# A graph layer with 16 experts on one core: an earlier place for the W_self halves, and expert rows placed by DMA instead of by products

## The chip, the cores and the metric

The kernel runs on one core of a Trainium2 chip. The metric is the device time of one execution in microseconds. Besides three timed runs there is one profiled execution, from which every row below comes.

## The reference, cut to what matters

```python
xn = layernorm(x)                                     # x: 625 x 512 float32
x = x + gnn(xn) + mix(xn)
x = x + ffn(layernorm(x))

def gnn(x):   # 10625 edges, 3 relations, 3 node types
    xr = einsum('nd,rde->rne', x, W_rel)
    agg = segment_sum(xr[edge_type, src] + b_rel[edge_type], dst)
    h_self = einsum('nd,tde->tne', x, W_self)[node_type, arange(625)] + b_self[node_type]
    return relu(h_self + agg)

def mix(x):   # 8 heads of 64: linear attention with relu, weights Wqkv and Wproj
    ...

def ffn(x):   # 16 experts of 512 x 512, room for int(1.2 * 625 / 16) = 46 rows each
    probs = softmax(x @ switch_w.T + switch_b)
    routes, route_probs = argmax(probs), max(probs)
    pos = rank of the row among the rows of its expert
    buf = zeros(16, 46, 512).at[routes, pos].set(x)
    y = einsum('ecd,efd->ecf', buf, expert_w) + expert_b[:, None, :]
    out = where(pos < 46, y[routes, min(pos, 45)], x) * route_probs
```

## The kernel before, in words

**Tiles and precision.** The 625 rows are 5 tiles of 125 (`NT`, `T`), the 512 columns 4 chunks of 128 (`KC`). A float32 product is made of float16 products: each operand is split in a high half and a low half (what is left of 256 times the value), and high times high, low times high and high times low are added up. ScalarE (ACT) writes the high half, VectorE (DVE) the low half from the same source and the high one.

**One list sets the order.** `TASKS` (lines 241 to 297) is written out by hand. TensorE (PE), ACT and DVE each walk it once and issue for every task what is theirs, so the list is the queue of all three. GpSimd (POOL) and SyncE (SP) have programs of their own. Tasks that the change touches or the prediction names:

- `("turn", m, kc)`: PE transposes four 128x128 blocks of a weight matrix from its stage into one bank (`turn`, line 740), ACT writes the high half (line 990) and DVE the low one (`turned_low`, line 1106). e0 to e15 are the experts. The banks for all transposed things (`tbank`) are a ring of three: the fourth use waits until the first has been emptied.
- `("direct", m, h)`: a half of a matrix that needs no transpose (W_rel r0 to r2, W_self s0 to s2); ACT (line 1017) and DVE (line 1259) split it straight from its stage. `S` is the list of the six for W_self.
- `("mm", m, t)` and `("self", j)`: 12 products of 512 columns each (line 752). The self products run on rows sorted by node type; job j's matrix is read from a table, so `("self", 0)` waits for all six W_self halves and its engine then reads the job number. `JOBS` is 7.
- `("win", w)`: the edges are counted into 20 windows of the adjacency by 5 products (line 764) of one-hots: `onehot_h`, which DVE makes in `("oh", w)` (line 1246, five instructions), and `onehot_l`, the row one-hots, which POOL makes (line 654, five instructions a window), but for every fourth window (w % 4 == 3), where DVE does it in one instruction (line 1358). `wins(a, b)` is the windows a to b-1, each with ("oh", w + 2). There are four buffers of row one-hots, so those of window w need window w-4's products done.
- `("xt", t)`, `("den", t)`, `("qt", t)`: transposes of the sorted rows; five linked DVE instructions (lines 1331 to 1336) that scale the queries; the transposes of these.
- `("ot", ...)`, `("y", t)`: the attention output. `("agg", t, part)`: the aggregation, 30 products a tile (line 921). It needs the 15 small bias-row DMAs (`s_brows`), which POOL issues (lines 691 to 696) behind the store and the gather of the self terms (lines 681 and 684).
- `("route", i)`: from the logits DVE makes the slot of each row, 48 for each expert, and its one-hot in `slot_of` (line 1435: 768 wide), then the indices in `slots`.
- `("dp", half, part, kc)`: the dispatch. Five products (line 954) of the rows (high or low part) with the slot one-hots bring the rows of eight experts, transposed, into one bank; ACT (line 1009) or DVE (line 1456) copies it to `bT`. Half 0 (experts 0 to 7) runs ahead of the experts; the 8 tasks of half 1 lie between: one ahead of expert 0, one in each of experts 0 to 6.
- `("ex", e, kc)`: two products (line 968) for one chunk of expert e. Behind an expert's fourth chunk ACT (line 1081) and DVE (line 1472) take the result out; behind each odd expert DVE scales the pair by a column of `owner` (line 1480), and POOL adds it to the output by an indirect DMA (line 728). The experts carry the turns of later ones: experts 1 and 2 those of e9, two each, 3 and 4 those of e10, and so on up to 13 and 14.
- `("base", t)`: two DVE instructions a tile (lines 1460, 1464). Tiles 0 and 1 come behind expert 0, 2 and 3 behind expert 1, 4 behind expert 2.

**The owner table.** Which row a slot holds goes through DRAM: POOL waits for the slots (`s_slot`), gathers the expert biases (line 711, five indirect DMAs), scatters the owners (line 716, five), waits for them, loads the table (line 721) and waits for that. DVE waits for the table (`s_own`) at expert 1, ahead of line 1480.

**SyncE.** SP loads the matrices in the order of `MATS` into three stages, each load released when the stage's last turn is in its bank. Behind the last turn of e10 it first waits for all `base` tiles, stores the output rows (line 542), and then loads e13.

Of the kernel before, what the change touches and what calls it, by code (L numbers as in the profile page):

```python
# [5 lines left out]
def gps_layer_kernel(  # L6
# [30 lines left out]
    ALU = mybir.AluOpType  # L37
# [47 lines left out]
    with ctx:  # L85
# [3 lines left out]
        def sem(name):  # L89
# [18 lines left out]
        slot_of = early[:, 0:NT * EX * CS // 2].bitcast(F16).rearrange("p (t s) -> p t s", t=NT)  # L108
# [14 lines left out]
            .rearrange("p (k e c) -> p k e c", k=KC, e=EX)  # L123
        attn = sb("attn", [P, HP, P], F32)
# [20 lines left out]
        NL = 4  # L145
        onehot_l = sb("onehot_l", [P, NL, J, P], F16)
# [45 lines left out]
        sorted_y = nc.dram_tensor("sorted_y_scratch", (N, D), F32, kind="Internal").ap()  # L192
        owner_dram = nc.dram_tensor("owner_scratch", (NBT * P, 2), F32, kind="Internal").ap()
# [37 lines left out]
        def wins(a, b):  # L231
# [22 lines left out]
        TASKS += [("ot", 0), E0[0], ("ot", 1), E0[1], ("ot", 2), ("ot", 3), ("ot", HP), *wins(17, 18), E0[2],  # L254
                  ("y", 0), E0[3], *wins(18, 19), ("y", 1), E1[0], *wins(19, 20), ("y", 2), E1[1], ("order",), ("sw",),
                  ("y", 3), E1[2], E1[3], ("y", 4)]
# [82 lines left out]
        for task in TASKS:  # L339
# [3 lines left out]
            elif kind in ("x", "xt"):  # L343
                tr.add(task, "AD")
# [103 lines left out]
        s_slot = sem("slots_ready")  # L448
# [58 lines left out]
        def window_bank(b):  # L507

            return abank[b][:, 0:HW]
# [45 lines left out]
        def _(pool):  # L555
# [91 lines left out]
            def row_onehots(w):  # L647

                if w % NL == NL - 1:
                    return  # L650
# [856 lines left out]
```

## Time and profile before

| | |
|---|---|
| timed runs | 313.62, 315.30, 317.59 us; median 315.3 |
| the profiled execution, its own time | 315.39 us |
| its span, first to last instruction | 313.6 us |
| busy in the span | PE 276.4, DVE 220.9, POOL 149.9, ACT 124.2 us |
| mean granted clock of PE | 0.957 |
| moved by DMA | 38.18 MB, 122 GB/s over the span |

Times in the rows are from the start of the span. The span and the execution's own time differ by 1.8 us. Half clock shows as 0.5 in the column of the granted clock.

### The profile page before, as it was taken

Reading aid. Unit: us, or ns where it says so; the run is one execution under the profiler, and the core shown is the slowest. Engines: PE = TensorE matmul, PEld = TensorE weight load, DVE = VectorE, ACT = ScalarE, POOL = GpSimd, SP = SyncE. Lnnn points to the kernel's source line nnn. Section 1 sums busy time; section 2 is a strip of 40 time slices with the busy share of each in tenths; the row PEclk is TensorE's granted clock in tenths of the full one; section 3 lists DMA queues with packets and bytes.
Section 4 is the critical chain, followed back from the end, with each engine's and each line's share of the span. In section 5 each row is a group of like instructions: output and inputs, shape, how many; then the busy total and the mean of one; then the engine's idle time right before and its main releaser. Section 6 shows DMA issues by size and latency. Waiting matters only on the chain.

```text
span 313.6 us, 4581 instructions
## 1 busy us (share of the span) xinstructions
PE 276.4 (88%) x1484; PEld 161.6 (52%) x1484; DVE 220.9 (70%) x533; ACT 124.2 (40%) x214; POOL 149.9 (48%) x204
## 2 busy tenths in 40 slices
PE   0689998999999997599999999999968986999960
PEld 0445556554444554244465556666545554677730
DVE  3845676784999999657795448767978458668860
ACT  1343310534353467034272233433263343566640
POOL 8923590397999999548417900000102740034311
PEclk9999999999999999599999999999995899899995
DMA  6982403159914033500056445333133724298211
GB/s 182 331 162 89 135 11 138 40 164 236 282 29 137 2 96 105 206 0 3 1 163 203 106 133 147 121 136 111 44 119 134 222 75 135 67 298 228 42 19 18
DMA packets 20294, 38.18 MB, mean 122 GB/s; under 512 B 3372, under 2 KB 3530, under 8 KB 20273
## 3 DMA queue, kind: packets, MB, share of 16 engines
q1 hardware_dynamic: 15200, 29.83, 30.2%
q0 software_dynamic: 5072, 8.09, 10.6%
q8 instruction: 12, 0.20, 0.3%
q14 instruction: 10, 0.07, 0.1%
HBM read 33.14 MB, written 5.81 MB: 124 GB/s over the span
## 4 chain that ended last, share of the span: by engine, by line
PE 70%; DVE 12%; POOL 7%; issue 4%; DMA 2%; ACT 2%; POOLq 1%; ACTq 0%
PE mbank L752 28%; PE tbank L740 11%; PE mbank L921 10%; PE mbank L968 7%; PE abank L764 5%; PE mbank L883 4%; DVE early L1246 2%; DVE wlo L1259 2%; PE mbank L838 1%; DMA owner_scratch<-token,slots 1%; DVE xlo L1106 1%; PE tbank L954 1%; POOL owner_scratch L716 1%; PE mbank L866 1%; DMA owner<-owner_scratch 1%
## 5 line engine op out<-in xcount | busy, mean ns | idle before, releaser
L740 PE MATMUL tbank<-ident,stage 128*128 128x128 f32 x320 | 50.9, 288 | 14.9 <-DMA stage<-in_L_mix_Wqkv_dram 10.0
L752 PE MATMUL mbank<-whi,xhi 128*128 128x512 f16 (+1 forms) x148 | 57.4, 388 | 5.8 <-issue 5.2
L654 POOL TENSOR_SCALAR onehot_l<-iota_s,wkeys 128x125 f16<-128x125 f16 x75 | 55.5, 755 | 9.9 <-PE abank L764 9.8
L752 PE MATMUL mbank<-wlo,xhi 128*128 128x512 f16 (+1 forms) x148 | 57.4, 388 | 0.0
L752 PE MATMUL mbank<-whi,xlo 128*128 128x512 f16 (+1 forms) x148 | 57.3, 387 | 0.0
L740 PEld LDWEIGHTS tbank<-ident,stage 128*128 128x128 f32 x320 | 41.7, 149 | 28.7 <-issue 17.2
L990 ACT ACTIVATE whi<-tbank 128x512 f16<-128x512 f32 x44 | 26.1, 597 | 41.5 <-PE tbank L740 41.5
L1246 DVE TENSOR_SCALAR early<-iota_s,wkeys 128x480 f16<-128x480 f16 x100 | 34.3, 406 | 6.2 <-PE abank L764 6.1
L1106 DVE SCALAR_TENSOR_TENSOR wlo<-tbank,whi 128x512 f16<-128x512 f32 x44 | 29.2, 685 | 9.5 <-ACT whi L990 9.3
L921 PE MATMUL mbank<-xr,at_sb 126*128 126x512 f16 (+1 forms) x150 | 35.7, 379 | 0.0
L728 POOL DMA_INDIRECT out_dram<-early,owner x8 | 11.8, 1477 | 36.8 <-DVE early L1480 36.2
L752 PEld LDWEIGHTS mbank<-whi,xhi 128*128 128x128 f16 (+1 forms) x148 | 14.7, 100 | 22.5 <-issue 6.8
L752 PEld LDWEIGHTS mbank<-whi,xlo 128*128 128x128 f16 (+1 forms) x148 | 14.7, 99 | 18.2 <-issue 1.5
L764 PE MATMUL abank<-early,onehot_l 128*128 128x480 f16 x100 | 23.5, 366 | 0.0
L752 PEld LDWEIGHTS mbank<-wlo,xhi 128*128 128x128 f16 (+1 forms) x148 | 14.7, 99 | 16.2 <-issue 1.4
L708 POOL MEMSET at_sb<- 32x1024 f16 x1 | 0.9, 946 | 45.8 <-PE mbank L921 45.8
L921 PEld LDWEIGHTS mbank<-xr,at_sb 126*128 126x128 f16 (+1 forms) x150 | 14.6, 99 | 13.3
L1472 DVE SCALAR_TENSOR_TENSOR early<-mbank,early 48x512 f32<-48x512 f32 x16 | 10.9, 683 | 12.7 <-ACT early L1081 11.7
L954 PE MATMUL tbank<-early 125*128 125x384 f16 x80 | 18.2, 378 | 0.8 <-issue 0.6
L1031 ACT ACTIVATE xr<-mbank 125x512 f16<-125x512 f32 x15 | 9.0, 597 | 24.4 <-PE mbank L752 24.3
L1106 DVE SCALAR_TENSOR_TENSOR xlo<-tbank,xhi 128x500 f16<-128x500 f32 (+1 forms) x18 | 12.0, 676 | 8.0 <-ACT xhi L993 7.7
L1106 DVE SCALAR_TENSOR_TENSOR early<-tbank,early 128x512 f16<-128x512 f32 x20 | 13.3, 683 | 5.7 <-ACT early L990 5.5
(246 smaller groups left out, 467.9 us busy)
## 6 DMA issues: line engine op xcount, KB each, us to landing
stage<-in_L_ffn_expert_w_dram SPq DMA_DIRECT2D x16, 1024.0 KB, 5.3
stage<-in_L_gnn_W_rel_dram SPq DMA_DIRECT2D x3, 1024.0 KB, 5.8
stage<-in_L_gnn_W_self_dram SPq DMA_DIRECT2D x3, 1024.0 KB, 6.1
stage<-in_L_mix_Wqkv_dram SPq DMA_DIRECT2D x2, 1024.0 KB, 13.5
x_sb<-in_x_dram SPq DMA_DIRECT2D x5, 224.0 KB
xs<-sorted_x_scratch POOLq DMA_DIRECT2D x1, 1120.0 KB, 9.0
sorted_y_scratch<-xs POOLq DMA_DIRECT2D x1, 1120.0 KB, 5.6
out_dram<-x_sb SPq DMA_DIRECT2D x1, 1120.0 KB
```

Of the source, the lines that this page charges most:

```text
L654: last = nc.gpsimd.tensor_scalar(onehot_l[:, w % NL, j, 0:T], iota_s[:, 0:T], wkeys[:, w, 0, j:j + 1], None, ALU.is_equal)
L728: pool.indirect_dma_start(out, bass.IndirectOffsetOnAxis(ap=owner[0:HALF + CS, i, 0:1].bitcast(U32), axis=0), yexp[0:HALF + CS, i % NY, :] ...
L740: last = nc.tensor.transpose(tr.bank(task)[:, i, 0:n], chunk, ident[0:n, 0:n])
L752: last = nc.tensor.matmul(bank, lhs, rhs[:, kc, :], start=first, stop=(kc == KC - 1 and n == 2))
L764: last = nc.tensor.matmul(window_bank(b), onehot_l[:, l, j, :], onehot_h[:, o, j, :], start=(first and j == 0), stop=(final and j == J - 1 ...
L883: last = nc.tensor.matmul(mr.bank(task)[:], oT[:, part, g, cols], w[:, g, :], start=(g == 0 and n == 0), stop=(g == HP - 1 and n == 2))
L921: last = nc.tensor.matmul(mr.bank(u)[:], at_sb[0:held, n, t * P:(t + 1) * P], xr[0:held, part, n, :], start=(n == 0 and part == 0), stop=( ...
L954: last = nc.tensor.matmul(slots_in(task), xf[0:T, part, t, kc * P:(kc + 1) * P], slot_of[0:T, t, half * EH * CS:(half + 1) * EH * CS], sta ...
L968: last = nc.tensor.matmul(mr.bank(u)[0:HALF + CS, :], bT[:, i, e, 0:HALF + CS], w[:, i, :], start=(i == 0 and n == 0), stop=(i == KC - 1 a ...
L990: ins = nc.scalar.activation(hi_of(task[1])[:, :, i * P:(i + 1) * P], bank[:], ACT.Copy, scale=WS)
L1106: V.scalar_tensor_tensor(out=low, in0=tr.bank(task)[:, :, 0:low.shape[2]], scalar=scale, in1=high, op0=ALU.mult, op1=ALU.subtract).then_in ...
L1246: last = V.tensor_scalar(onehot_h[:, o, j, :], iota_s[:, 0:HW], float(shift), codes[:, j], ALU.add, ALU.is_equal)
```

## The change

It does five things.

1. `S[0]` to `S[5]` (the W_self halves) move ahead in the list by one or two tasks' groups each. Each window from window 9 on, `DEN[2]`, `QT[2]` and the later ones move back, so that fewer of them stand before `("self", 0)`.
2. DVE makes the row one-hots of windows 3, 7 and 11 only (`HELPED`); POOL also makes those of windows 15 and 19.
3. The slot one-hots are 384 wide, for experts 0 to 7.
4. The eight tasks `("dp", 1, ...)` go, and with them 40 products. In their place POOL stores zeros to the upper half of a scratch in DRAM, ahead of time. Behind the load of the owner table it scatters all rows (five indirect DMAs of up to 125 rows of 2 KB) to their slots there. In expert 4, behind its two turns, ACT waits for these scatters and issues four loads of 128 rows (256 KB each), one for each pair of experts.
5. `("gx", i)` transposes the rows of one pair like a turn: four transposes on PE, the high half by ACT (128 x 384), the low half by DVE in two instructions. They stand in experts 4, 6, 8 and 10, `("gx", 4)` in expert 4 itself behind `("gload",)`. Experts 8, 10, 12 and 14 wait for theirs.

With `weave`, expert 4 runs as: ex(4,0), the last two turns of e10, ex(4,1), gload, ex(4,2), gx 4, ex(4,3). The text writes ex(4,1) for `("ex", 4, 1)`.

```diff
-        slot_of = early[:, 0:NT * EX * CS // 2].bitcast(F16).rearrange("p (t s) -> p t s", t=NT)
+        slot_of = early[:, 0:NT * EH * CS // 2].bitcast(F16).rearrange("p (t s) -> p t s", t=NT)
+        zeros = sb("zeros", [P, D], F32)
...
+        xg = [early[:, 1024 + i * D:1024 + (i + 1) * D] for i in range(3)] + [xr_all[:, -2 * D:].bitcast(F32)]
...
+        HELPED = (3, 7, 11)
...
-                  R2[1], ("mm", "r1", 2), QT[1], *wins(2, 3), ("mm", "r1", 3), DEN[2], *wins(3, 4), ("mm", "r1", 4),
-                  *wins(4, 5), QT[2]]
+                  R2[1], ("mm", "r1", 2), QT[1], *wins(2, 3), ("mm", "r1", 3), S[0], *wins(3, 4), ("mm", "r1", 4),
+                  S[1], *wins(4, 5)]
...
-        TASKS += [("mm", "r2", 0), S[0], *wins(5, 6), ("mm", "r2", 1), XT[0], S[1], *wins(6, 7), ("mm", "r2", 2), XT[1],
-                  S[2], *wins(7, 8), ("mm", "r2", 3), XT[2], S[3], *wins(8, 9), ("mm", "r2", 4), XT[3], S[4], S[5],
-                  *wins(9, 10), XT[4]]
+        TASKS += [("mm", "r2", 0), S[2], *wins(5, 6), ("mm", "r2", 1), XT[0], S[3], *wins(6, 7), ("mm", "r2", 2), XT[1],
+                  S[4], *wins(7, 8), ("mm", "r2", 3), XT[2], S[5], *wins(8, 9), ("mm", "r2", 4), XT[3], XT[4]]
         JOBS = NT + NTY - 1
-        LATE = {1: [DEN[3]], 3: [DEN[4], QT[3]], 5: [QT[4]]}
+        LATE = {0: [DEN[2]], 2: [DEN[3], QT[2]], 4: [DEN[4], QT[3]], 6: [QT[4]]}
         for j in range(JOBS):
-            TASKS += [("self", j), *wins(10 + j, 11 + j), *LATE.get(j, [])]
+            TASKS += [("self", j), *wins(9 + j, 10 + j), *LATE.get(j, [])]
...
+        GX = {4: [("gload",), ("gx", NBT // 2)], 6: [("gx", NBT // 2 + 1)], 8: [("gx", NBT // 2 + 2)],
+              10: [("gx", NBT // 2 + 3)]}
         TASKS += dispatch(0)[0:2] + E8[2:3] + dispatch(0)[2:4] + E8[3:4] + dispatch(0)[4:]
-        beside = dispatch(1)
-        TASKS += beside[0:1]
...
-            other = other + beside[e + 1:e + 2]
+            other = other + GX.get(e, [])
...
+            link(nc.gpsimd.memset(zeros[:], 0.0))
+            pool.dma_start(slot_dram[NBT // 2 * P:].rearrange("(i p) d -> p i d", p=P),
+                           zeros[:].unsqueeze(1).to_broadcast([P, NBT // 2, D])).then_inc(s_zero, 16)
...
             pool.dma_start(owner[:], owner_dram.rearrange("(i p) c -> p i c", p=P)).then_inc(s_own, 16)
+            pool.wait_ge(s_zero, 16)
+            for t in range(NT):
+                pool.indirect_dma_start(slot_dram, bass.IndirectOffsetOnAxis(ap=slots[:, 0, t:t + 1].bitcast(U32), axis=0),
+                                        xs[:, t, :], None, bounds_check=NBT * P - 1, oob_is_err=False)\
+                    .then_inc(s_rows, 16)
...
+                elif kind == "gx":
+                    pe.wait_ge(s_xg[i - NBT // 2], 16)
+                    turn(task, row_chunks(xg[i - NBT // 2]))
...
+                if kind == "gload":
+                    act.wait_ge(s_rows, 16 * NT)
+                    for n in range(NBT // 2):
+                        rows = slice((NBT // 2 + n) * P, (NBT // 2 + n + 1) * P)
+                        act.dma_start(xg[n], slot_dram[rows, :]).then_inc(s_xg[n], 16)
...
+                    elif kind == "gx":
+                        ins = nc.scalar.activation(routed(0, i), gathered(task), ACT.Copy, scale=WS)
...
+                elif kind == "gx":
+                    tr.wait_act(dve, task)
+                    for h in range(2):
+                        last = V.scalar_tensor_tensor(out=routed(1, i)[:, :, h, :], in0=gathered(task)[:, :, h, :], scalar=WS,
+                                                      in1=routed(0, i)[:, :, h, :], op0=ALU.mult, op1=ALU.subtract)
+                    last.then_inc(tr.dve, 1)
```

## Rows read from the trace of the kernel before

**Rows 1.** The windows: stretch, length, busy us (instructions) by engine, clock, DMA share, GB/s

```profile
120.00:128.90 8.90, 3.75 (x22) 2.12 (x20) 8.90 (x15) 4.27 (x7) 8.90 (x11) 0.85 0.34 120
128.90:133.50 4.60, 4.56 (x12) 1.73 (x13) 1.74 (x5) 0.00 (x0) 0.76 (x2) 0.56 0.63 228
262.00:265.20 3.20, 0.13 (x2) 0.04 (x1) 3.13 (x6) 0.40 (x1) 0.00 (x0) 1.00 0.80 310
265.20:269.40 4.20, 4.20 (x18) 2.78 (x19) 3.64 (x6) 1.19 (x2) 0.00 (x0) 0.61 0.00 0
275.00:280.00 5.00, 5.00 (x32) 3.42 (x31) 3.73 (x6) 3.00 (x7) 0.75 (x1) 1.00 0.99 303
```

**Rows 2.** The timeline of PE at the first self product: start, us, what, idle before

```profile
128.94 0.60 PE L752 MATMUL mbank<-whi,xhi 128*128 x1 [5.19 <-issue]
```

**Rows 3.** The timeline of DVE, 99 to 131 us

```profile
99.82 0.68 DVE L1331 TENSOR_TENSOR early<-early 125x512 f32<-125x512 f32 x1
...
102.46 1.79 DVE L1246 TENSOR_SCALAR early<-iota_s,wkeys 128x480 f16<-128x480 f16 x5
...
125.26 2.46 DVE L1259 SCALAR_TENSOR_TENSOR wlo<-stage,whi 128x1024 f16<-128x1024 f32 x2
127.65 0.89 DVE L1358 TENSOR_TENSOR onehot_l<-iota_s,wkeys 128x625 f16<-128x625 f16 x1
...
129.97 0.67 DVE L1106 SCALAR_TENSOR_TENSOR xlo<-tbank,xhi 128x500 f16<-128x500 f32 x1
```

**Rows 4.** The chain that ended last, in order of time: start, us, what

```profile
133.68 1.01 PE abank L764 x5
...
153.56 2.59 PE mbank L752 x12
...
181.86 1.30 PE mbank L921 x6
183.16 0.44 PE tbank L740 x4
...
275.62 0.81 PE tbank L954 x5
```

**Rows 5.** The timeline of POOL, 145 to 262 us

```profile
145.59 7.32 POOL L654 TENSOR_SCALAR onehot_l<-iota_s,wkeys 128x125 f16<-128x125 f16 x10 [0.50 <-PE abank L764]
157.78 1.49 POOL L681 DMA_DIRECT2D sorted_y_scratch<-xs  x2 [4.87 <-DVE xs L1275]
...
177.66 1.44 POOL L696 DMA_DIRECT2D at_sb<-brow  x3
...
258.23 0.94 POOL L721 DMA_DIRECT2D owner<-owner_scratch  x1 [4.09 <-DMA owner_scratch<-token,slots]
```

**Rows 6.** The timeline of DVE, 238 to 262 us

```profile
238.05 1.08 DVE L1435 TENSOR_SCALAR early<-iota_s,rt 125x768 f16<-125x768 f16 x3
...
250.14 0.56 DVE L1456 CAST at_sb<-tbank 128x384 f16<-128x384 f32 x1 [1.10 <-PE tbank L954]
...
261.06 0.49 DVE L1480 TENSOR_SCALAR early<-early,owner 112x512 f32<-112x512 f32 x1 [1.38 <-DMA owner<-owner_scratch]
```

**Rows 7.** The timeline of PE, 250 to 273 us

```profile
250.80 0.39 PE L968 MATMUL mbank<-whi,at_sb 128*112 128x512 f16 x1
...
265.19 0.63 PE L740 MATMUL tbank<-ident,stage 128*128 128x128 f32 x4 [3.07 <-DVE wlo L1106]
...
267.77 1.81 PE L954 MATMUL tbank<-early 125*128 125x384 f16 x5
...
272.04 0.98 PE L954 MATMUL tbank<-early 125*128 125x384 f16 x5
```

**Rows 8.** The tile sorted_x_scratch: ns min/median/max of its DMA instructions, and their landing

```profile
L636 POOL DMA_INDIRECT sorted_x_scratch<-xs,rank x5: 977/1100/2548, 59.6 to 65.1; - x5
...
DMA to landing us min/median/max: 2.7/2.9/9.2
```

**Rows 9.** The timeline of SP's queue, 255 to 295 us

```profile
271.80 0.90 SPq L542 DMA_DIRECT2D out_dram<-x_sb  x2
```

More of the change, by code:

```diff
@@ L123, in gps_layer_kernel @@
             .rearrange("p (k e c) -> p k e c", k=KC, e=EX)
+        xr_all = xr[:].rearrange("p h t d -> p (h t d)")
+        xg = [early[:, 1024 + i * D:1024 + (i + 1) * D] for i in range(3)] + [xr_all[:, -2 * D:].bitcast(F32)]
         attn = sb("attn", [P, HP, P], F32)
@@ L192, in gps_layer_kernel @@
         sorted_y = nc.dram_tensor("sorted_y_scratch", (N, D), F32, kind="Internal").ap()
+        slot_dram = nc.dram_tensor("slot_scratch", (NBT * P, D), F32, kind="Internal").ap()
         owner_dram = nc.dram_tensor("owner_scratch", (NBT * P, 2), F32, kind="Internal").ap()
@@ L343, in gps_layer_kernel @@
             elif kind in ("x", "xt"):
+                tr.add(task, "AD")
+            elif kind == "gx":
                 tr.add(task, "AD")
@@ L448, in gps_layer_kernel @@
         s_slot = sem("slots_ready")
+        s_zero = sem("slot_rows_cleared")
+        s_rows = sem("rows_scattered")
+        s_xg = [sem(f"slot_rows_in{i}") for i in range(NBT // 2)]
         s_xhi = sem("tokens_hi")
@@ L509, in window_bank, with routed, gathered @@
             return abank[b][:, 0:HW]
+        def routed(part, i):
+            return bT[:, :, 2 * i:2 * i + 2, part * HALF:part * HALF + CS]
+        def gathered(task):
+            return tr.bank(task)[:].rearrange("p k (e c) -> p k e c", e=2)[:, :, :, 0:CS]
         def slots_in(task):
@@ L647, in row_onehots @@
             def row_onehots(w):
-                if w % NL == NL - 1:
+                if w in HELPED:
                     return
@@ L827, in _ @@
                     pe.wait_ge(s_oh, i + 1)
-                    pe.wait_ge(s_ohl, i + 1 - (i + 1) // NL)
+                    pe.wait_ge(s_ohl, sum(w not in HELPED for w in range(i + 1)))
                     window(i % 2, i % NL, i % 2, True, True).then_inc(s_ohf, 1)
@@ L960, in _ @@
                     if i == 0:
-                        if e % EH == 0:
+                        if e == 0:
                             for part in range(2):
-                                tr.wait_emptied(pe, ("dp", e // EH, part, KC - 1))
+                                tr.wait_emptied(pe, ("dp", 0, part, KC - 1))
+                        elif e >= EH and e % 2 == 0:
+                            tr.wait_emptied(pe, ("gx", e // 2))
                         wait_split(pe, f"e{e}")
@@ L979, in _ @@
                 kind, i = task[0], task[-1]
-                if kind in ("turn", "x", "xt", "qt", "sw", "lx"):
+                if kind == "gload":
[3 more added lines that the diff above has]
+                        act.dma_start(xg[n], slot_dram[rows, :]).then_inc(s_xg[n], 16)
+                if kind in ("turn", "x", "xt", "qt", "sw", "lx", "gx"):
                     if kind == "turn" and i == 0:
@@ L1356, in _ @@
                         dve.wait_ge(s_ohf, i - 1)
-                    if i % NL == NL - 1:
+                    if i in HELPED:
                         V.tensor_tensor(onehot_l[:, i % NL, :, 0:T], iota_s[:, 0:T].unsqueeze(1).to_broadcast([P, J, T]),
@@ L1397, in _ @@
                                     ALU.subtract, ALU.mult).then_inc(s_ln, 1)
+                elif kind == "gx":
+                    tr.wait_act(dve, task)
[3 more added lines that the diff above has]
+                    last.then_inc(tr.dve, 1)
                 elif kind == "xl":
```

8 lines of the change are left out of this document (4 added, 4 removed).

## The prediction

> **What bounds the kernel now.** I read the page's busy table first (TensorE busy 88% of the span), then the chain that ended last (70% of it TensorE), then the windows and timelines of the places where TensorE is idle. Two of them concern this change.
>
> The first is before the first self product. TensorE is busy 3.75 us in the 8.9 us from 120.0, VectorE and GpSimd all 8.9 [rows 1]; it waits 5.19 us and starts at 128.94 [rows 2]. VectorE works off its queue without a pause, and the last two low halves of W_self end at 127.72 (125.26 + 2.46) [rows 3]. Then TensorE runs 4.6 us at a granted clock of 0.56 [rows 1], so the first product group takes 4.7 us, to the window product at 133.68, where a full-speed one takes 2.59 [rows 4].
>
> The second is in the experts. VectorE stands at expert 1 until the owner table lands, 261.06 [rows 6]; TensorE waits 3.07 us for a low half behind it, until 265.19 [rows 7], and then has 4.2 us at clock 0.61 [rows 1]. From 269.4 to 300 TensorE has no idle time, and five products of the second dispatch half take 0.81 us there, four transposes 0.44 [rows 4].
>
> **Part 1, the order before the self products.** Before the first self product VectorE loses DEN[2] (from 99.82 to 102.46: 2.64 us) and the one-hots of window 11 with the helped row one-hot (127.65 to 129.97: 2.32 us) [rows 3]; QT[2] and window 9 go behind it too. The six low halves (2.46 us for two) stay, but all stand ahead of the one-hots of window 10. VectorE's queue ended at 130.6; less 2.64, 2.32 and some 0.45 us of waits around 107 us it ends at 125.2. Behind the last low half stay the one-hots of window 10, a low half of r2 and two of xt, 3.9 us, so it is done at 121.3. TensorE's own queue is done at 123.75 now (128.94 less 5.19), at 122.7 without window 9's 1.01 us [rows 2, 4]. Between the release and the first product stand 1.2 us now (127.72 to 128.94), partly to read the job number; I let 0.6 of it remain: start at 123.2. Gain 5.7 us; the clock stays up, which gives the group's 2.0 us back (4.6 less 2.59). At the end of the last self product, 156.15 now (153.56 + 2.59 [rows 4]), that makes 7.7 us; window 9's 1.01 us is paid later: 6.7.
>
> What is late next: GpSimd. It now makes the row one-hots of windows 15 and 19 too, five instructions of 3.1 to 3.7 us together (ten in 7.32) [rows 5]. Window 15's lie between window products 3.6 us apart. Window 19's need window 15's product, which comes right behind the last self product (148.4 + 1.0), so they run to 152.8. The store of the self terms, held until then, goes out at 157.78 now, and the last of the 15 bias-row transfers at 179.1 (21.3 us later), landing 1.5 to 2 us later (the owner load takes 1.9 from the end of its issue to 261.04) [rows 5, 6]. So the rows are in at about 175.6 to 176.5; TensorE, which starts aggregating at 181.86 now [rows 4], would be there at 175.1. I take 1.2 us of wait: **part 1 gains 5.5 us**. Bounds: 7 if the rows are in time, 3.5 if GpSimd is slower beside VectorE (3.7 a window and one more stall) or half of the old wait stays. The moved DEN and QT steps lie beside the self products: VectorE is busy 1.74 us of the first 4.6 us of that stretch [rows 1]; without that cover a DEN is 2.64 us.
>
> The zeros (a memset and a 1 MB store) are issued behind the bias rows, where GpSimd then has 46 us of idle time; cost nothing. Without that cover: some 1.5 us, like the two issues at 157.78 [rows 5].
>
> **Part 2, routing.** The three slot one-hots (125x768) of the last batch take 1.08 us [rows 6]; half as wide I take 0.65. They stand ahead of the slots on VectorE: the whole chain to the owner table comes **0.4 us earlier** (0 to 0.5).
>
> **Part 3, the second dispatch half.** Removed: 8 tasks of five products, 6.5 us of TensorE. Which of it was on the path? The first (before expert 0) covered VectorE's eviction of the first half's last bank (250.14 to 250.70); expert 0 starts at 250.80 [rows 6, 7] and would wait for that anyway: nothing. The next three (251, 255, 260 us) lie ahead of the wait for the owner table: without them TensorE is only earlier at that wait. The ring of three banks is now free of them, so it gets one turn further: with the tasks in order, it stalls at the second turn of e10 (which needs the bank of e9's third turn, evicted behind the owner wait), from about 260.2 to 265.05. After it: that turn, ex(3,2), ex(3,3), ex(4,0), two turns of e10, ex(4,1), ex(4,2), mostly at half clock, to 270.3. Before, the same point is 272.04, as the task at 267.77 took 1.6 us at half clock [rows 7]. Gain so far 1.7 us.
>
> Here stands the new wait. ACT issues the four loads behind its eviction of e10's last turn, and TensorE needs the first load two expert chunks (0.86 us) after that turn. Queued behind it in order are experts 4 to 15. The load is issued about 0.8 us after the turn, so the stall is nearly the load's own time from issue to landing. No load of 256 KB from HBM stands alone in this trace. From below: 2.8 us, as the 8 KB owner load takes from its issue at 258.23 to 261.04 [rows 5, 6]; at the rate of the weight load in 262 to 265.2 us (310 GB/s) [rows 1] another 0.85 would be 3.7, of which the issue part overlaps. From above: SP issues the 1.25 MB store of the output and e13's load at this very moment, since it is released by the same turn [rows 9]; behind all of the store (4.1 us at 303 GB/s [rows 1]) it is 7. I take 3.7, near the owner load, with the bytes at half or full rate. A stall like it (3.07 us at 262) lowered the clock, and the 4.2 us at 0.61 lost 1.65 us [rows 1, 7]; I charge 1.7.
>
> The Trainium skill, page "DMA: Bandwidth & Descriptors", section "Queues, rings and completion order", says that each DMA engine takes turns between the queue rows with work, and that SP and ACT have a row each. By that rule the load does not wait for the whole store, as the third rival has it. The same page's fixed cost of about 2.0 us plus bytes / 436 GB/s makes 2.6 us (an estimate by the page); by it the sum would be 1.1 us less.
>
> Do the rows arrive in time? The five scatters are issued behind the owner load: 259.5 + 5 x 1.4 (1.1 us each and 0.3 between two, as the sorted_x scatters of the same 2 KB rows) = 266.5, landing 2.9 like those: 269.4, less 0.4 [rows 5, 8]. ACT asks at about 270: hidden, by 1 us. From below they are in at 268; from above one of those scatters took 9.2 us.
>
> So: gx 4 ends at 270.3 + 3.7 + 0.44 = 274.4, where the old task ended at 272.85 (272.04 + 0.81) [rows 4, 7]: +1.6; clock +1.7; two old tasks less (1.62), three gx turns more (1.3): **part 3 costs 3.0 us**. ACT has eight evictions less and four more; VectorE gains eight short ones, 0.3 us each (192 of 512 elements of 0.68), and is busy 3.73 of 5 us there [rows 1]. The second to fourth load are in long before experts 6 to 10. The 1 MB of loads delays the store and e13 by some 3 us; e13's first turn is 16 us behind its issue. The adds to the output wait for the store; at expert 8 VectorE waits 1.0 us for the first; it comes later itself now, so nothing changes.
>
> **Sum.** -5.5 - 0.4 + 3.0 = -2.9 us. The profiled execution took 315.39 us (span 313.6, 1.8 around it), at the median of 315.3: **312.5 us**.
>
> **Rivals.**
> 1. The load lands in about 2.8 us and the clock stays up, and the bias rows are in time: part 1 gives 7, part 2 0.4, part 3 costs 0.5: 308.5. For: the DMA engines are idle in 265.2 to 269.4 (0.00) [rows 1]. Against: 3.07 us was enough once. Chance 0.22.
> 2. Part 1 gives only 2 us: the wait moves from VectorE to GpSimd, whose one-hots and bias rows are late by 3 us or more. For: both engines are full before 130 [rows 1]. Against: its one-hots take 3.66 us in the self stretch, the window products are 3.6 apart (2.59 + 1.01), and it is up to three windows ahead [rows 4, 5]. 316. Chance 0.15.
> 3. The other side: the rows go through HBM too late. The last scatter lands after 275 (9.2 us), or the first load stands behind the store; TensorE stalls 8 to 12 us at gx 4, and the clock falls. It decides from a stall of 6.6 us on, where it eats all of parts 1 and 2. At 10 us: 312.5 + 6.3 = 318.8, slower than before. For: the store and e13's load go out at the same moment [rows 9], and the DMA engines are busy 0.99 of 275 to 280 us [rows 1]. Against: it is the small first one of four, from another engine's queue. Chance 0.15.
>
> **Chances.** The forecast (310 to 315) has 0.48. A measurement of this kernel tells about 2% (6.3 us) from no change: under 309.0 or over 321.6. Faster takes most of rival 1 and a little of the forecast: 0.26; slower is the far end of rival 3: 0.06; within 2%: 0.68. The range from 307.5 to 317.5 leaves out the best of rival 1 and most of rival 3. The size of the load's landing (2.8 to 7 us) and of part 1 (3.5 to 7) make it so wide.
>
> **What would show it.** Part 1: the idle time of TensorE ahead of the first self product under 1 us, that product at 123 to 124, full clock there; a wait of 0 to 2 us at the first aggregation, ended by a bias-row DMA. Part 3: a wait of TensorE ahead of gx 4, ended by the DMA of the slot rows, 3 to 5 us, then a clock near 0.6 for about 4 us; no wait ahead of the other three. Owner table 6 us earlier by the clock. The forecast is wrong if gx 4 waits under 2 or over 6 us, if ACT stands waiting for the scatters, or if the self products start after 126.

## The result and the profile after

The changed kernel takes 318.66 us (median of 20 runs, 315.15 to 320.41) where the kernel before takes 314.44 us (20 runs). The ratio is 1.0133, with an interval from 1.0109 to 1.0158: 1.3% slower. Ratios here leave out executions in a second, slower state, so they can differ a little from the quotient of two medians. I had forecast 312.5 us, 0.9% faster, with a range to 317.5. Both the sign and the range are missed. The change is within 2% of no change, which had 0.68. The profiled executions say the same: a span of 317.9 us against 313.6.

First the timeline of TensorE (PE) after the change, at the three places of the prediction: the first self product, the first aggregation, the experts.

```profile
124.05 0.39 PE L777 MATMUL mbank<-whi,xhi 128*128 x1 [0.22 <-issue]
...
179.29 1.46 PE L946 MATMUL mbank<-xr,at_sb 127*128 127x512 f16 x6 [2.85 <-DMA at_sb<-brow]
...
248.65 0.39 PE L998 MATMUL mbank<-whi,at_sb 128*112 128x512 f16 x1 [0.70 <-issue]
...
266.62 1.09 PE L765 MATMUL tbank<-ident,stage 128*128 128x128 f32 x4 [8.23 <-DVE wlo L1143]
...
274.90 0.66 PE L765 MATMUL tbank<-ident,early 128*128 128x128 f32 x4 [3.28 <-DMA early<-slot_scratch]
...
305.56 0.42 PE L998 MATMUL mbank<-xhi,at_sb 128*112 128x512 f16 x1 [0.58 <-DVE xlo L1143]
```

Put beside the rows of before, the lead of TensorE runs like this. The first self product is 4.9 us earlier (128.94 in [rows 2]). The first aggregation is 2.4 us earlier (181.70 in the timeline of before) and would have been 5.3 earlier without its new wait of 2.85 us. The first product of expert 0 is 2.15 us earlier (250.80 in [rows 7]). The wait for the low half of expert 9's third turn, which VectorE makes only behind the owner table, was 3.07 us and is now 8.23 us; TensorE goes on 1.4 us *later* than before (265.19 in [rows 7]). A second new wait, of 3.28 us, stands at gx 4. The span ends 4.3 us later.

One thing of these differences is no effect of the change: in this execution the scatters of [rows 8], which stand ahead of every edit, begin at 61.15 us instead of 59.6. Six kernels below with the same new order start their self products at 122.2 to 122.9, and four at 123.8 to 124.04; in the six these scatters begin at 59.3 to 59.9 us, in the four at 60.8 to 61.1. So an execution comes 1.3 us earlier or later to this point by itself, and the trace of before is an early one, this a late one. The medians above are over 20 runs each and differ by 4.2 us; but where single executions are compared below, I take the time **from the first self product to the end of the span**: 193.9 us here (317.9 less 124.05).

Two small DMAs from GpSimd's queue stand behind the first two of these waits: the last bias rows, and the owner table, for which VectorE waits. Their rows among the DMA issues of the page after (queue, count, KB each, us from issue to landing), with those of the larger transfers near them:

```profile
slot_scratch<-zeros POOLq DMA_DIRECT2D x1, 1024.0 KB, 7.6
early<-slot_scratch ACTq DMA_DIRECT2D x3, 256.0 KB, 8.1
slot_scratch<-xs,slots POOLq DMA_INDIRECT x5, 3.3
at_sb<-brow POOLq DMA_DIRECT2D x3, 1.2 KB, 4.8
owner<-owner_scratch POOLq DMA_DIRECT2D x1, 8.0 KB, 5.9
```

In the trace before, the three 1.2 KB transfers of bias rows landed in 1.5 us, and the 8 KB owner table in 2.8. Their issues and the reader of the owner table, from the timelines of POOL and DVE after:

```profile
153.33 1.48 POOL L698 DMA_DIRECT2D sorted_y_scratch<-xs  x2
...
173.21 1.43 POOL L713 DMA_DIRECT2D at_sb<-brow  x3
...
175.47 0.83 POOL L716 DMA_DIRECT2D slot_scratch<-zeros  x1 [0.30 <-POOL zeros L715]
...
256.60 0.94 POOL L741 DMA_DIRECT2D owner<-owner_scratch  x1 [3.18 <-DMA owner_scratch<-token,slots]
...
262.49 0.48 DVE L1523 TENSOR_SCALAR early<-early,owner 112x512 f32<-112x512 f32 x1 [5.72 <-DMA owner<-owner_scratch]
```

GpSimd issues both earlier than before, by 4.45 us (157.78 in [rows 5] to 153.33, and 177.66 to 173.21) and by 1.6 us. So GpSimd is not late; the transfers take longer. What runs beside them is seen on SP's queue, which holds the 1 MB weight loads of experts 4 and 12:

```profile
173.45 0.37 SPq L565 DMA_DIRECT2D stage<-in_L_ffn_expert_w_dram  x1
...
256.26 0.37 SPq L565 DMA_DIRECT2D stage<-in_L_ffn_expert_w_dram  x1
```

Before, the first of them was issued at 178.87, 1.2 us behind the first of the last three bias-row transfers, and the second at 260.04, 1.8 us behind the owner load. Now one is issued 0.24 us behind the first of those three and the other 0.34 us ahead of the owner load. The windows after show the DMA engines full just then (the columns are those of [rows 1]):

```profile
177.00:178.00 1.00, 0.00 (x0) 0.00 (x0) 0.69 (x1) 0.14 (x1) 0.92 (x1) 1.00 1.09 412
178.00:179.00 1.00, 0.00 (x0) 0.00 (x0) 0.00 (x0) 0.00 (x0) 0.00 (x0) 1.00 1.04 423
179.00:190.00 11.00, 10.71 (x52) 6.21 (x53) 3.28 (x5) 2.54 (x5) 0.00 (x0) 0.84 0.38 116
...
259.00:260.00 1.00, 0.00 (x0) 0.00 (x0) 0.00 (x0) 0.00 (x0) 0.85 (x1) 1.00 1.03 399
260.00:270.00 10.00, 3.38 (x13) 2.41 (x14) 7.40 (x12) 1.08 (x2) 3.58 (x4) 0.66 0.32 116
```

In the trace before, the DMA share is 0.09 from 175 to 177 us and 0.01 from 256 to 260. Here it is over 1.0 at both places, at some 400 GB/s. TensorE does nothing in the three 1 us windows, and from 178 to 179 and 259 to 260 us no other engine is busy either, but for GpSimd's issue of a scatter. Behind each wait the granted clock is low: 0.84 over 11 us is 1.8 us lost (11 x 0.16). Of the 5.3 us lead that TensorE would have had at the aggregation, 2.85 go to the wait and some 1.8 to the clock. SP's load of e5, which a turn of TensorE releases, is 0.7 us earlier than before (186.37 against 187.10).

### The profile page after: what moved, and what is told of

It reads as the page before. It is cut to its first block, busy times and chain, and to the rows that moved or that the text cites. A ratio compares the mean times of both kernels' runs of the same rounds, so it can differ in the third digit from the quotient of the medians.

```text
span 317.9 us, 4560 instructions
## 1 busy us (share of the span) xinstructions
PE 274.4 (86%) x1460; PEld 161.5 (51%) x1460; DVE 219.9 (69%) x539; ACT 121.8 (38%) x210; POOL 162.7 (51%) x221
## 4 chain that ended last, share of the span: by engine, by line
PE 66%; POOL 12%; DMA 6%; DVE 6%; issue 6%; ACT 1%; POOLq 1%; ACTq 0%
PE mbank L777 30%; PE tbank L765 11%; PE mbank L946 10%; PE mbank L998 7%; PE abank L789 5%; DMA owner<-owner_scratch 2%; DMA sorted_y_scratch<-xs 2%; POOL owner_scratch L736 2%; DMA at_sb<-brow 2%; PE mbank L863 1%; DMA early<-slot_scratch 1%; POOL xs L701 1%; POOL xr L708 1%; POOL xr L710 1%; POOL onehot_l L671 1%
## 5 line engine op out<-in xcount | busy, mean ns | idle before, releaser
L765 PE MATMUL tbank<-ident,stage 128*128 128x128 f32 x320 | 52.1, 294 | 19.8 <-DMA stage<-in_L_mix_Wqkv_dram 10.3
L671 POOL TENSOR_SCALAR onehot_l<-iota_s,wkeys 128x125 f16<-128x125 f16 x85 | 61.2, 737 | 3.0 <-PE abank L789 2.9
L765 PEld LDWEIGHTS tbank<-ident,stage 128*128 128x128 f32 x320 | 43.1, 153 | 33.6 <-issue 22.2
L946 PE MATMUL mbank<-xr,at_sb 126*128 126x512 f16 (+1 forms) x150 | 37.0, 389 | 2.8 <-DMA at_sb<-brow 2.8
L1283 DVE TENSOR_SCALAR early<-iota_s,wkeys 128x480 f16<-128x480 f16 x100 | 33.5, 398 | 2.9 <-PE abank L789 2.9
L1092 ACT ACTIVATE at_sb<-abank 126x480 f16<-126x480 f32 x20 | 11.4, 568 | 18.1 <-PE abank L789 18.1
L1025 ACT ACTIVATE early<-tbank 128x512 f16<-128x512 f32 x20 | 11.8, 597 | 12.1 <-PE tbank L765 12.1
```

The lines of the kernel that those rows point to most:

```text
L671: last = nc.gpsimd.tensor_scalar(onehot_l[:, w % NL, j, 0:T], iota_s[:, 0:T], wkeys[:, w, 0, j:j + 1], None, ALU.is_equal)
L765: last = nc.tensor.transpose(tr.bank(task)[:, i, 0:n], chunk, ident[0:n, 0:n])
L946: last = nc.tensor.matmul(mr.bank(u)[:], at_sb[0:held, n, t * P:(t + 1) * P], xr[0:held, part, n, :], start=(n == 0 and part == 0), stop=( ...
L1025: ins = nc.scalar.activation(hi_of(task[1])[:, :, i * P:(i + 1) * P], bank[:], ACT.Copy, scale=WS)
L1092: nc.scalar.activation(window_rows(i), window_bank(i % 2)[0:T + 1, :].rearrange("p (s r d) -> p s r d", s=NT, r=R), ACT.Copy).then_inc(s_a ...
L1283: last = V.tensor_scalar(onehot_h[:, o, j, :], iota_s[:, 0:HW], float(shift), codes[:, j], ALU.add, ALU.is_equal)
```

## The experiments

The theory (E in the expectations, W for the weight loads at the aggregation): TensorE is earlier, so it releases SP's 1 MB weight loads earlier; these now run beside the two small DMAs from GpSimd, and the small ones land late. Its rivals: the zeros' store delays the bias rows (Z), and the scatters issued behind the owner load delay it (S). All ratios are against the kernel before, run on the same chip.

**1. Part 1 alone.** The new order of the tasks in the kernel before, with the 80 products and no zeros; the core of its diff:

```
+        HELPED = (3, 7, 11)
...
-                if w % NL == NL - 1:
+                if w in HELPED:
...
-        LATE = {1: [DEN[3]], 3: [DEN[4], QT[3]], 5: [QT[4]]}
+        LATE = {0: [DEN[2]], 2: [DEN[3], QT[2]], 4: [DEN[4], QT[3]], 6: [QT[4]]}
```

> The kernel before with part 1 alone: the new order of the list and the row one-hots of windows 15 and 19 on GpSimd. The dispatch stays 80 products, there are no zeros, no row scatters, no loads. Theory Z (in the changed kernel the 1 MB store of zeros delays the last bias-row DMAs): without it the bias rows land 1.5 to 2 us behind their last issue, aggregation starts at about 177 (179.3 with zeros, 181.7 before), the clock does not fall there, and the kernel is faster by 4 to 5 us, ratio 0.985. Theory W (the 1 MB load of e4, released 5.4 us earlier and now running when the last bias rows are under way, delays them): aggregation starts at about 179, the clock falls, and the gain is 0.7 to 1.5 us, ratio 0.996 to 1.0.

It took 315.27 us, ratio 1.004 (1.0002 to 1.0077), span 313.6: part 1 alone brings nothing, a little less even than the 0.996 to 1.0 of theory W. The timeline of PE:

```profile
177.59 2.72 PE L921 MATMUL mbank<-xr,at_sb 127*128 127x512 f16 x6 [2.97 <-DMA at_sb<-brow]
...
265.12 1.09 PE L740 MATMUL tbank<-ident,stage 128*128 128x128 f32 x4 [5.49 <-DVE wlo L1106]
```

The wait of 2.97 us is there with no zeros in the program, and the granted clock behind it is 0.70 from 177 to 188 us. The bias rows land in 5.0 us; e4's load was issued at 171.63, the last three bias rows at 171.42. The zeros' store is cleared of it. The owner table is late here too, with no scatter in the program: it was issued at 256.76 and landed in 4.2 us, with e12's load 0.8 us behind it.

**2. Part 3 alone.** The changed kernel with the old order (and windows 15 and 19 helped as before):

```
-        HELPED = (3, 7, 11)
+        HELPED = (3, 7, 11, 15, 19)
```

> The changed kernel with the old order of the list (windows 15 and 19 on VectorE): parts 2 and 3 alone. If part 1 gave 1 us in the changed kernel, as its trace says at the time of the slots, this is 5 us slower than before, ratio 1.016. If part 1 gave the 5.5 us that were forecast and part 3 cost it all and more, it is 9 to 10 us slower, 1.03.

320.5 us, ratio 1.0124 (1.0057 to 1.019), span 319.2, between no change and the smaller of the two losses that I had expected (1.016). The self products start at 128.28 behind 4.72 us of waiting; the bias rows land in 1.5 us although the zeros follow them; the owner table takes 6.5, with e12's load issued 0.34 us behind it. TensorE waits 8.14 us there and 2.89 at gx 4. So the second half of the loss belongs to part 3 alone: as the products ahead of the owner wait are gone, TensorE gets to the turn that releases e12's load sooner.

**3. Scatters behind the owner table.** GpSimd waits for the owner table first:

```
+            pool.wait_ge(s_own, 16)
             pool.wait_ge(s_zero, 16)
...
-            pool.wait_ge(s_own, 16)
```

> The changed kernel with the five row scatters issued only when the owner table has landed. Theory S (the scatters behind it delay the owner load: 5.9 us against 2.8): the load lands in about 3 us again, VectorE goes on at about 259.5, 3 us earlier; the rows are in later (about 270), so gx 4 waits 5 to 6 us in place of 3.3; in all 0 to 2 us faster than the changed kernel, ratio 1.007 to 1.013. Theory E (the 1 MB load of e12, issued 0.3 us ahead of the owner load where it came 1.8 us behind it before, delays it): landing stays 5 to 6 us, the rows come 3 us later still, ratio 1.02.

320.29 us, ratio 1.0218 (1.015 to 1.0286), span 318.7; from the first self product on 2.5 us more than the changed kernel (196.3). The owner table still took 5.5 us, with no scatter in flight and e12's load issued 0.5 us ahead of it. S falls. The price of the later scatters shows at gx 4 (timeline of PE):

```profile
262.78 1.09 PE L765 MATMUL tbank<-ident,stage 128*128 128x128 f32 x4 [8.02 <-DVE wlo L1143]
...
275.84 1.12 PE L765 MATMUL tbank<-ident,early 128*128 128x128 f32 x4 [8.09 <-DMA early<-slot_scratch]
```

**4. e12's load behind the owner table.** The changed kernel with one wait on SP:

```
+                if m == f"e{EX - 4}":
+                    sp.wait_ge(s_own, 16)
```

> The changed kernel with SP's load of e12 held until the owner table has landed; the scatters stay where they are. Theory E: the owner load lands in about 3 us, VectorE goes on at 259.5, 3 us faster than the changed kernel, ratio 1.004. Theory S: landing stays 5 to 6 us, nothing gained, ratio 1.013. If both add up, landing is 4 to 5 us in each of the two runs.

314.31 us, ratio 1.0005 (0.9967 to 1.0043), span 312.5: 4.0 us less than the changed kernel from the first self product on (189.8). The owner table lands in 2.8 us, as in the trace before, with the scatters behind it. The timeline of POOL, then of PE:

```profile
255.31 0.94 POOL L743 DMA_DIRECT2D owner<-owner_scratch  x1 [1.74 <-DMA owner_scratch<-token,slots]
256.55 1.01 POOL L746 DMA_INDIRECT slot_scratch<-xs,slots  x1 [0.30 <-issue]
```

```profile
178.13 2.72 PE L948 MATMUL mbank<-xr,at_sb 127*128 127x512 f16 x6 [3.06 <-DMA at_sb<-brow]
...
262.27 1.09 PE L767 MATMUL tbank<-ident,stage 128*128 128x128 f32 x4 [5.24 <-DVE wlo L1145]
...
271.18 0.66 PE L767 MATMUL tbank<-ident,early 128*128 128x128 f32 x4 [3.27 <-DMA early<-slot_scratch]
```

The wait at the aggregation, which this edit does not touch, stays.

**5. Both loads held.** Also e4's load, until the bias rows are in:

```
+                if m == "e4":
+                    sp.wait_ge(s_brows, 16 * (4 * R + NTY))
```

> The changed kernel with two loads of SP held: e4's until the bias rows are in, e12's until the owner table is in. Theory W (a 1 MB weight load that is released just ahead of small GpSimd DMAs makes them land 3 us late): the bias rows land in 1.5 to 2 us at about 174.5, aggregation starts when TensorE is ready (about 175), without the 3 us wait and without the 3 to 4 us at half clock behind it: 4 us faster than with e12 held alone, span about 308.5, ratio 0.987. If something else is next (the zeros, the rows of the store), the wait shrinks by under 1 us and the ratio stays at 1.0.

311.18 us, ratio 0.9863 (0.9805 to 0.9921), span 309.0. The bias rows land in 1.5 us, TensorE has no wait at the aggregation, and the window from 176 to 190 us has it busy throughout at full clock:

```profile
176.00:190.00 14.00, 14.00 (x83) 8.52 (x82) 9.04 (x20) 4.87 (x9) 1.56 (x6) 1.00 0.84 227
```

e4's load goes out at 175.71, 1.1 us behind the last bias-row issue, and nobody waits for it. VectorE's step behind the owner table, in experiment 4 and then in this one:

```profile
258.14 0.49 DVE L1525 TENSOR_SCALAR early<-early,owner 112x512 f32<-112x512 f32 x1 [2.73 <-DMA owner<-owner_scratch]
```

```profile
255.21 0.49 DVE L1527 TENSOR_SCALAR early<-early,owner 112x512 f32<-112x512 f32 x1 [2.98 <-DMA owner<-owner_scratch]
```

From the first self product on it is 185.0 us: two waits on SP take 8.9 us off the changed kernel. The ratios of the two kernels, each against the kernel before, say nearly the same: 1.0133 and 0.9863, 2.7% apart.

**6. The later turns of gx, with both loads held.** The loads stay at expert 4, the transposes go to experts 6, 7, 8 and 10:

```
-        GX = {4: [("gload",), ("gx", NBT // 2)], 6: [("gx", NBT // 2 + 1)], 8: ...
+        GX = {4: [("gload",)], 6: [("gx", NBT // 2)], 7: [("gx", NBT // 2 + 1)], 8: ...
```

> The same with the first two gx tasks in experts 6 and 7 in place of 4 and 6; the four loads are issued in expert 4 as before. Theory G (the 3.3 us ahead of gx 4 are the load's own landing and cost their time and the clock behind it): wait gone, full clock, 4 to 5 us faster than the one above, ratio 0.972. Rival: the wait for the load had been hiding another, on the turns behind VectorE's one at the owner table or on the first add to the output at expert 8; then 1 to 2 us faster.

308.89 us, ratio 0.9795 (0.9741 to 0.985), span 306.4; from the first self product on 182.5, 2.5 us less than with both held, between the 4 to 5 us of theory G and the 1 to 2 of its rival. The wait for the load is gone, and another took part of its place:

```profile
269.36 0.63 PE L769 MATMUL tbank<-ident,stage 128*128 128x128 f32 x4 [2.24 <-DVE wlo L1147]
```

What VectorE waits for in turn is ScalarE. The timeline of ACT, its queue (ACTq) among it:

```profile
262.47 2.41 ACTq L1018 DMA_DIRECT2D early<-slot_scratch  x3
264.90 2.27 ACTq L1018 DMA_DIRECT2D xr<-slot_scratch  x1
267.27 0.59 ACT L1122 ACTIVATE early<-mbank 48x512 f32<-48x512 f32 x1 [4.29 <-issue]
```

ScalarE issues four loads, and its next eviction is 4.3 us late. The prediction had put the issues at nothing.

**7. Part 1 alone with e4's load held.** The kernel of experiment 1 with the hold of experiment 5 for e4:

> Part 1 alone with e4's load held until the bias rows are in; the dispatch as before. Theory W: part 1 alone then gives what its trace shows until the first aggregation: 5 us faster than before, ratio 0.984, where without the hold it gave nothing (1.004). But the owner load can still meet e12's load (4.2 us to land there): then 3 us, 0.99.

310.28 us, ratio 0.9823 (0.977 to 0.9876), span 309.8; from the first self product on 186.0 against 191.4 without the hold, 5.4 us less. The bias rows land in 1.5 us. The owner table takes 4.1, with e12's load 1.4 us behind it.

**8. The later gx alone.** The changed kernel with the edit of experiment 6 only:

> The changed kernel with nothing but the first two gx tasks in experts 6 and 7. The two late small DMAs stay. Theory G: 3.3 us of wait and 1 to 1.7 us of half clock less than the changed kernel, ratio 1.000 (0.996 to 1.004). Rival as above: 1.01.

316.43 us, ratio 1.0026 (0.997 to 1.0082), span 314.9; from the first self product on 192.0, 1.8 us less than the changed kernel. The waits for bias rows (3.05 us) and behind the owner table (7.81) stay. The ratio is as theory G had it (1.000), but of the 4 us and more that it expected against the changed kernel the traces show 1.8: the wait of 3.28 us at gx 4 is gone, and one of 2.22 us for a low half stands at a turn of e11, as in experiment 6.

**9 and 10. The four loads issued by SP.** Both weight loads held, and the four loads moved from ScalarE to SP, behind e12's load; in experiment 9 with the later gx, in experiment 10 with gx as in the change:

```
+                if m == f"e{EX - 4}":
+                    sp.wait_ge(s_rows, 16 * NT)
+                    for n in range(NBT // 2):
...
+                        sp.dma_start(xg[n], slot_dram[rows, :]).then_inc(s_xg[n], 16)
```

> Both loads of SP held, gx in experts 6, 7, 8, 10, and the four slot-row loads issued by SP behind e12's load instead of by ACT. Theory A (ACT is held by issuing its four loads, 4.7 us in two pieces, so its evictions of expert 3 and later come 4.2 us late and TensorE waits 2.2 us for a low half at a turn of e11): no wait of more than 1 us at those turns, the kernel 2 to 3 us faster than with ACT's loads, ratio 0.972. Rival: ACT waited for the DMA engines' landing or the scatters, whoever issues; then the same wait, ratio 0.979, or VectorE's tasks of experts 6 and 7 are what is late.

> Both loads held, the slot-row loads issued by SP, gx where the changed kernel has them (experts 4, 6, 8, 10). SP can issue as soon as the last scatter is in, about 1 us ahead of ACT, and ACT is free: the wait ahead of gx 4 shrinks from 3.3 to about 2 us and the clock may stay up; ratio 0.976 to 0.982.

Experiment 9 took 306.93 us, ratio 0.9736 (0.9666 to 0.9806), span 305.8; experiment 10 took 306.0 us, ratio 0.9727 (0.9655 to 0.9798), span 304.3. With gx in its old place SP's queue, and then PE, show:

```profile
260.21 1.29 SPq L575 DMA_DIRECT2D early<-slot_scratch  x3
261.54 0.43 SPq L575 DMA_DIRECT2D xr<-slot_scratch  x1
262.07 0.90 SPq L563 DMA_DIRECT2D out_dram<-x_sb  x2
```

```profile
256.97 1.09 PE L774 MATMUL tbank<-ident,stage 128*128 128x128 f32 x4 [4.58 <-DVE wlo L1147]
...
263.02 0.66 PE L774 MATMUL tbank<-ident,early 128*128 128x128 f32 x4 [1.06 <-DMA early<-slot_scratch]
```

The same four loads are issued in 1.72 us; on ScalarE they took 4.68. They land in 3.0 us (the fourth 5.1), and the wait at gx 4 falls from 3.28 to 1.06. From the first self product on it is 181.6 us, 3.4 less than with ScalarE issuing (experiment 5); experiment 9 has 182.0, so the later gx adds nothing to it. Against experiment 6, which differs from 9 in the issuing engine alone, 9 has 0.5 us less where I had expected 2 to 3; its wait of 2.24 us at a turn of e11 is gone. The kernel of experiment 10 beats both kernels of the study, the one before by 2.7% and the changed one by about 4% (0.9727 / 1.0133).

These two experiments do not show that the engine is the cause of the shorter issue. On SP the four loads also go out ahead of the 1.25 MB store of the output and of e13's load (262.07 above); in every kernel where ScalarE issues them, SP issues that store at the same moment or up to 1.1 us ahead of the first of them. In the changed kernel ScalarE's first issue took 0.37 us like one of SP's, and the later ones grew (the timeline of ACTq, then of SPq; the two issues in 2.06 us took 0.53 and 1.50):

```profile
270.80 0.37 ACTq L1014 DMA_DIRECT2D early<-slot_scratch  x1
271.21 2.06 ACTq L1014 DMA_DIRECT2D early<-slot_scratch  x2
273.29 2.31 ACTq L1014 DMA_DIRECT2D xr<-slot_scratch  x1
```

```profile
270.79 0.90 SPq L559 DMA_DIRECT2D out_dram<-x_sb  x2
```

That transfers in flight hold the later issues up is a rival that no run here tests.

**11. Part 1 alone with both loads held.** The 80 products as before, so that the two dispatches stand side by side:

> Part 1 alone, the dispatch with its 80 products, e4's load held until the bias rows are in and e12's until the owner table is in. It prices part 3: against the kernel with both loads held and the rows by DMA (0.9863), and against the one with later gx (0.9795). If the owner load lands in 2.8 us in place of 4.1: 1.5 us faster than with e4 held alone, ratio 0.978; then the 40 products are cheaper than the changed kernel's DMAs (by 2 to 3 us), and equal to the version with later gx.

308.78 us, ratio 0.9758 (0.9682 to 0.9834), span 307.5. From the first self product on it has 184.7 us. The rows through HBM as the change has them, held, have 185.0: by these two executions no difference. The ratios, from two chips, say something else, 0.9863 with the rows through HBM against 0.9758 with the products, 1% or some 3 us for the products, as I had expected (2 to 3); but the intervals overlap. So the price of part 3 with both loads held lies between 0 and some 3 us. With SP issuing the loads the rows through HBM have 181.6, a gain of 3.2 us over the products. The ratios 0.9758 and 0.9727 can't be told apart, so this gain rests on one profiled execution of each.

The landings side by side, from the timelines and the DMA issues of each trace. The lag is from the issue of the small DMA to that of SP's 1 MB load (minus: the load came first; for the bias rows, to the first of the last three):

| small DMA | kernel | lag, us | landing, us |
|---|---|---|---|
| bias rows | before, experiment 2 | +1.2, +1.2 | 1.5, 1.5 |
| | experiments 5, 6, 7, 9, 10, 11 | +2.5 in each | 1.5 in each |
| | changed kernel, experiments 1, 3, 4, 8 | +0.2 in each | 4.8, 5.0, 5.1, 4.9, 5.0 |
| owner table | before | +1.8 | 2.8 |
| | experiments 4, 5, 6, 9, 10 | none | 2.8 in each |
| | experiment 11 | none | 3.8 |
| | experiments 7, 1 | +1.4, +0.8 | 4.1, 4.2 |
| | changed kernel, experiments 3, 8, 2 | -0.3, -0.5, -0.6, +0.3 | 5.9, 5.5, 5.2, 6.5 |

A load that comes within about half a microsecond of the small one adds 2.4 to 3.7 us; with none, or one well behind, it is 1.5 and 2.8 us. One row does not fit: in experiment 11 nothing of SP's is beside the owner table (DMA share 0.24 at most in 252 to 253 us), and it took 3.8 us. What makes that microsecond is open, and with it how much of the 4.1 and 4.2 above it is the load's.

## Why the prediction was wrong

**Part 1, up to the self products: right.** TensorE starts them at 124.05 (122.2 to 122.9 in executions that begin as early as that of before), where 123.2 was forecast, after 0.22 us of waiting, and at full clock (the next products start 0.22 us apart). GpSimd held too: it was never late with its one-hots, and the store of the self terms went out at 153.33, in time for the sum.

**Part 1, at the aggregation: the step that failed first.** I had the last bias rows "landing 1.5 to 2 us later" and a wait of 1.2 us, so that part 1 gained 5.5. The wait was 2.85 us and the clock fell with it; by e5's release the gain was 0.7 us in this execution, and 1.2 in that of experiment 1, which begins early (185.91 against 187.10). The 1.5 to 2 us was read off rows in which the DMA engines were idle, and I took it as a property of the transfer. I had drawn the consequence of an earlier TensorE for its own queue and for GpSimd's, but not for SP's: the turns of e0 and e1 that it finishes earlier free the stages of later experts, and e4's load moved by 5.4 us, from 1.2 us behind the first of the last three bias rows to 0.24 us behind it. Experiments 1 and 7 differ in this load alone, and by 5.4 us, the whole of what part 1 was to bring.

Rival 2 had the place right, late bias rows, but blamed GpSimd's one-hots, and GpSimd issued in time; its 316 lies below the measured 318.7. Rival 3 had 318.8, which is luck: its mechanism, rows that come late through HBM at gx 4, did not occur in this kernel (3.28 us of wait there, not 8 to 12). And none of the three signs that the prediction named as proof against itself came up: the self products started before 126, gx 4 waited between 2 and 6 us, and ScalarE did not wait for the scatters. What failed lay between them, where it had listed only what it expected to see: a wait of 0 to 2 us at the aggregation and an owner table 6 us earlier.

**Part 2** was forecast at 0.4 us earlier; the three one-hots take 0.78 us instead of 1.08, so 0.3.

**The owner table: the step that failed second.** I let part 3 begin from an owner wait that ends 5.9 us earlier by the clock, at 255.2. It ended at 262.49, 7.3 us later than that and 1.4 later than before. 3.1 us of it are the landing (5.9 instead of 2.8 us). The other 4.3 are the load's issue, 256.60 where 252.3 was forecast: nearly what was lost at the aggregation (5.5 less 0.7), and part of both is this execution's late beginning (1.3 us at the self products). The cause of the late landing is the same: I wrote that the removed products make TensorE "only earlier at that wait", but the turn ahead of that wait releases e12's load. Experiment 4 holds this load alone, experiment 5 that of e4 too. They bring the wait's end to 258.14 and to 255.21, which is the forecast's figure.

**Part 3, behind the owner table: right in mechanism and nearly in size in this kernel.** Forecast: a wait of 3.7 us at gx 4 with the clock low after it, 3.0 us in all. Measured: 3.28 us, then 1.1 us at full clock and a granted clock of 0.55 and 0.60 in the two windows from 276 to 280 us, and the lag against before grows by 2.5 us from the end of the owner wait (1.4) to the last expert (3.9 us, 305.56 against 301.67). The first load landed 4.05 us behind ScalarE's issue, near the assumed 3.7. The Trainium skill, page "DMA: Bandwidth & Descriptors", section "Anatomy of one DMA — SWDGE (gpsimd) path", has a fixed cost of about 2.0 us plus the bytes at 436 GB/s for DMAs from GpSimd; the 2.6 us that the prediction estimated from it for a load from ScalarE is 1.4 us under the measured time, and the measurement decides. The scatters were in, as forecast, and ScalarE did not wait for them; rival 3's long stall appeared only in experiment 3, where the scatters were put behind the owner table (8.09 us). The zeros' store cost nothing that shows, as costed. ScalarE's issues were not costed at all; they hold its queue for 4.7 us, which experiment 6 laid open. The clock's share is not fixed: in experiments 4 and 5 it stayed up behind the same wait (1.00 from 268 to 286 us), and what part 3 costs with both loads held is known only as between 0 and some 3 us (experiment 11).

So the sum, against the trace before: the owner load is issued 1.6 us earlier instead of 5.9, lands 3.1 later (+1.4 at the end of the wait), gx 4 adds 2.5, and 0.4 comes behind the last expert: +4.3 us, where -2.9 was forecast. The kernel of experiment 5, in which the two weight loads cannot meet the small DMAs, took 311.18 us. The forecast of 312.5 describes that kernel rather than this one: its owner wait ends at the forecast 255.2. It is not right there in every term either, as the 1.7 us charged for the clock at gx 4 were not lost.

The Trainium skill, page "DMA: Bandwidth & Descriptors", section "Queues, rings and completion order", says that a DMA engine takes turns between the rows of queues with work, a whole packet of some 9 to 17 descriptors at a time. I had cited it as a reason that ScalarE's load would not wait for a whole store: that load did land 4.05 us behind its issue though SP had issued the store 0.01 us ahead of it. The same rule says that a small DMA does wait for packets of the bulk load. The traces agree with the direction (the owner table's landing went from 2.8 to 5.9 us beside a 1 MB load, with 399 GB/s moved). No run here separates those packets from a slower answer of HBM, for which the same page, section "Latency and other measured facts", states 0.2 us on average and 2 us at high load.

## What to carry to other kernels

Whatever makes an engine earlier also makes earlier every prefetch that it releases: list those loads with their new issue times, and look at what small transfer on the critical path they will now meet. The landing of a small DMA is not a constant; take it from the trace for idle DMA engines and again for busy ones, and where the difference decides, let the bulk load wait for the small one's semaphore, if it has the slack (here two waits on SP were worth 8.9 us). Count the issue of a DMA on the engine that issues it: the next work of that engine stands behind it (4.3 us here). An engine with nothing urgent queued behind, and a place ahead of the bulk stores, served better here; which of the two did it is open.

## What the runs showed of the hardware

- A DMA of 1.2 KB landed in 1.5 us and one of 8 KB in 2.8 us with the DMA engines idle; within about half a microsecond of a 1 MB load from SP they took 4.8 to 5.1 and 5.2 to 6.5 us. Three of 8 KB fit neither group: 3.8 us with a DMA share of 0.24 at most beside it, 4.2 and 4.1 with the load 0.8 and 1.4 us behind.
- Four loads of 256 KB took 4.68 us to issue on ScalarE, beside a store and a load from SP, and 1.72 us on SP ahead of them; in the changed kernel ScalarE's four took 0.37, 0.53, 1.50 and 2.31 us. Why is open. Issued by ScalarE they landed in about 8 us and 9.4 (medians; the first of them in 4.05), by SP in 3.0 and 5.1.
- The granted clock fell to half after waits of TensorE of 2.85 us and more in the changed kernel (four transposes behind them take 1.02 to 1.09 us where they take 0.60). After the 3.28 us at gx 4 of experiment 5 it stayed up: the window from 267 us on. What tells the two cases apart is open.

```profile
267.00:272.00 5.00, 4.17 (x26) 3.18 (x27) 2.62 (x5) 2.67 (x5) 0.00 (x0) 1.00 1.01 312
```
